# Eleven products of zeros less on TensorE: between the memory stage and the second experts

## The chip, the cores and the metric

The kernel runs on all 8 NeuronCores of one Trainium2 chip. Each core takes 4 of the 32 sequences, which is 128 tokens of 256 features, and runs the same program on them; the cores don't talk to each other. The metric is the device time in microseconds of the slowest core. Before the change three runs took 402.29, 403.59 and 399.15 us, so the median is 402.29 us.

## The reference, cut to what matters

The reference is a stack of twelve residual blocks, each of the form `x = x + block(layernorm(x))`. Two of them and the norm between them matter here:

```python
def _layernorm(x, axis=-1, eps=1e-05):
    m = jnp.mean(x, axis=axis, keepdims=True)
    v = jnp.var(x, axis=axis, keepdims=True)
    return (x - m) / jnp.sqrt(v + eps)
...
    x = x + _L2_attn_ref(_layernorm(x, axis=-1), L2_attn_W_in, L2_attn_W_gate, L2_attn_b_gate, L2_attn_rms_w, L2_attn_W_out)
    x = x + _L2_ffn_ref(_layernorm(x, axis=-1), L2_ffn_gate_w, L2_ffn_w13, L2_ffn_w2, L2_ffn_sw13, L2_ffn_sw2)
```

`_L2_attn_ref` is a recurrent memory: the features go through one matrix, then through four gates, a scan over the 32 steps of a sequence, a root-mean-square norm over each of 4 heads of 64 features, a tanh, a gate, and an output matrix. `_L2_ffn_ref` is a layer of 16 experts of width 176 with a router that keeps the best 6 of them for each token, and a shared expert of width 352 beside them. The changed instructions multiply zeros by zeros and their results are read by nobody; what is computed is the same with and without them.

## The kernel before, in words

Each of the twelve blocks is a class with one method for each engine, and the program of an engine is the methods of that engine one after another, in the order x0, a0, f0, x1, s1, a1, f1, x2, m2, f2, x3, a3, q3. Nothing is scheduled at run time: an engine works through its own list and waits on semaphores. Weights come in through SyncE's queue (SP), whose list is written in the order in which TensorE takes them; the three rings of buffers hold several tiles ahead (7 for the experts' weights, ring_stream).

The three stages around the change are these.

m2, `NormedMemory` (the recurrent memory). TensorE transposes the normed features, multiplies by the first matrix, then by the gates' matrix (32 products of 128 columns, out of m_xp), and does two units of work for a later stage while the gates open and VectorE scans (`fill_tensor` with "m2.gates", the lines 727, 730, 395 and 737). Then a chain follows that goes from engine to engine: the mean squares of each head (L1371, TensorE), plus epsilon (L1437, VectorE), to the power -1/2 (L1417, GpSimd), spread over the features by TensorE (L1377, 8 instructions out of m_inverse_roots), multiplied in (L1439, VectorE), tanh (L1409, ScalarE), gated (L1444, VectorE, m_og) and multiplied by the output matrix (L1385, TensorE, 4 instructions out of w_m2out). Between L1377 and L1385 TensorE also adds the residual into the sum (`carry`, L1642, 2 instructions).

The norm of f2, `LayerNorm`: statistics on VectorE (L109, L111, L113), the power on GpSimd (L123), the normed features on VectorE (L117, xn), two transposes on TensorE (L137), and a copy to SBUF on ScalarE (L149, xnT).

f2, `Experts` for the second time (width 352 in 9 groups, 8 for the 16 experts by two and one for the shared expert). TensorE multiplies by the router (w_r, 4 instructions at L395 with 16 columns), and VectorE turns the logits into weights by a chain of 16 small operations and then multiplies the first group by them (L1322, f_h). Meanwhile TensorE does the gate and up products of groups 0 and 1 (8 instructions of 128x352 each, at L395 out of ring_stream), with the residual in between (L1642). From the first transposes of f_h on (L1198) it runs through the groups in turn: gate and up products of the next group, three transposes, six products for the way down (L1205).

Into the gaps of these chains the kernel issues products of a tile of zeros by itself (128x512, bf16) that write into a bank which is free at the time. The helper is `warm`, at L1646, and its instructions carry line 1649. A norm issues them ahead of its waits when it was made with `counts`:

```python
    def warm(self, pe, n, bank):

        for _ in range(n):
            pe.matmul(self.PS[:, bank, :], self.zeros[:, 0:P], self.zeros[:, :], start=True, stop=True)
...
        if self.counts:
            g.warm(pe, self.counts[0], self.bank)
            pe.wait_ge(s["aggr"], 3 * k + 1)
            g.warm(pe, self.counts[1], self.bank)
            pe.wait_ge(s["aggr"], 3 * k + 3)
            g.warm(pe, self.counts[2], self.bank)
            pe.wait_ge(s["rstd"], k + 1)
            g.warm(pe, self.counts[3], self.bank)
        pe.wait_ge(s["normed"], k + 1)
```

There are 32 of them in the program: 6 in the norm of x2 and 7 in its waits, 6 in the norm of m2 and 5 in its waits, and 8 in the norm of f2. The first experts, f1, are the same class as f2 and have none.

Of the kernel before, what the change touches and what calls it, by code (L numbers as in the profile page):

```python
# [33 lines left out]
class Feed:  # L34


    def __init__(self, nc, ctx):
        self.slots = {r: ctx.enter_context(nc.sbuf_tensor(f"ring_{r}", [P, n, width], F32)) for r, (n, width) in RINGS.items()}
        self.loaded = {r: [nc.alloc_semaphore(f"{r}{k}_loaded") for k in range(n)] for r, (n, _) in RINGS.items()}
        self.sum = {r: [0] * n for r, (n, _) in RINGS.items()}  # L40
        self.items, self.order, self.groups, self.freed = {r: [] for r in RINGS}, [], {}, {}
        self.nc = nc
# [48 lines left out]
class LayerNorm:  # L91
# [33 lines left out]
    def tensor(self, pe):  # L125
        g, s, k = self.g, self.s, self.k
# [9 lines that stand above are left out]
        for c in range(2):  # L136
            mm = pe.transpose(g.PS[:, 5, c * P:(c + 1) * P], self.xn[:, c * P:(c + 1) * P], g.ident)  # L137
        mm.then_inc(s["turned"], 1)
# [254 lines left out]
def accumulate(pe, out, pairs):  # L393
    for n, (lhsT, rhs) in enumerate(pairs):
        mm = pe.matmul(out, lhsT, rhs, start=(n == 0), stop=(n == len(pairs) - 1))  # L395
    return mm
# [762 lines left out]
class Experts:  # L1159
# [4 lines left out]
    def __init__(self, g, r, name, base, groups, width, spans, E, router, top_p=None, top_k=None):  # L1164
        self.g, self.r, self.name, self.base, self.N, self.width, self.spans = g, r, name, base, groups, width, spans
        self.E, self.router, self.top_p, self.top_k = E, router, top_p, top_k
        self.chunks = [(c, min(P, width - c)) for c in range(0, width, P)]
        self.s, self.ln = g.ex, LayerNorm(g, counts=(3, 2, 2, 1) if r else None)
        self.p = g.scratch(name + "_p", [P, E])
        self.mx, self.ex = g.scratch(name + "_mx", [P, 1]), g.scratch(name + "_ex", [P, E])  # L1170
        self.cmp, self.eq = [g.scratch(name + n, [P, E, E]) for n in ("_cmp", "_eq")]
        self.sg, self.h = [g.scratch(name + n, [P, 2, 512]) for n in ("_sg", "_h")]
        self.hT = g.at_PT[:, :, :].rearrange("p (u c) n -> p u c n", u=2)
        self.kept, self.total = g.adds, g.PS[:, 5, D:2 * D]
        g.adds += 1
        g.total = self.total, (self.s["down"], base + groups), True
# [158 lines left out]
class NormedMemory:  # L1335
# [16 lines left out]
    def tensor(self, pe):  # L1352
        g, s = self.g, self.s
        win, wg, wout = g.w["m2in"], g.w["m2gate"], g.w["m2out"]
        g.feed.wait(pe, "m2")
        g.fill_tensor(pe, "m2.start")
        self.ln.tensor(pe)
        self.ln.wait(pe)
        for m in range(2):
            mm = accumulate(pe, g.PS[:, 0, m * P:(m + 1) * P], [(win[:, c, m * P:(m + 1) * P], g.xnT[:, c, :]) for c in range(2)])  # L1360
        mm.then_inc(s["xprod"], 1)
        pe.wait_ge(s["xkept"], 1)
        for k, gate in enumerate(self.ORDER):
            for m in range(2):
                at = gate * 256 + m * P
                mm = accumulate(pe, g.PS[:, 1 + k, m * P:(m + 1) * P], [(wg[:, c, at:at + P], self.xp[:, c, :]) for c in range(2)])
            mm.then_inc(s["gated"], 1)
        g.fill_tensor(pe, "m2.gates")
        pe.wait_ge(s["squared"], 1)
        for m in range(2):  # L1370
            mm = pe.matmul(g.PS[:, 0, 2 * m:2 * m + 2], self.IG[:, m, :], g.headmean, start=True, stop=True)  # L1371
        mm.then_inc(s["meaned"], 1)
        g.warm(pe, 3, 1)
        pe.wait_ge(s["rooted"], 1)
        for h in range(4):
            at, m = h % 2 * 64, h // 2
            mm = pe.matmul(g.PS[at:at + 64, 0, m * P:(m + 1) * P], self.rn[:, h:h + 1].to_broadcast([P, 64]), g.ident,  # L1377
                           start=True, stop=True)
        mm.then_inc(s["meaned"], 1)
        g.warm(pe, 2, 1)  # L1380
        g.carry(pe, self.total, self.kept)
        pe.wait_ge(s["halved"], 1)
        pe.wait_ge(s["hidden"], 1)
        for c in range(2):
            mm = pe.matmul(self.total, self.OG[:, c, :], wout[:, c, :], start=False, stop=(c == 1))  # L1385
        mm.then_inc(s["product"], 1)
# [662 lines left out]
```

## Time and profile before

The profiled execution took 402.99 us as the runs are timed; its slowest core, core 3, spans 400.8 us from its first to its last instruction, which leaves 2.2 us around the span. It lies 0.7 us above the median of the three runs.

| core | span, us | mean granted TensorE clock |
|---|---|---|
| 0 | 396.1 | 0.891 |
| 1 | 393.1 | 0.886 |
| 2 | 394.8 | 0.891 |
| 3 | 400.8 | 0.873 |
| 4 | 400.6 | 0.871 |
| 5 | 398.3 | 0.884 |
| 6 | 398.4 | 0.859 |
| 7 | 397.8 | 0.875 |

PE is TensorE's products, PEld its loads of weights, DVE VectorE, ACT ScalarE, POOL GpSimd, SP SyncE. L395 is line 395 of the kernel. The granted clock is the share of full speed that the chip gave TensorE: it is either 1.00 (2.4 GHz) or 0.50 (1.2 GHz), and a figure between is the mean of a stretch that holds both. On core 3 the memory stage begins at about 252 us of the span, its output products are at 268 us, and the second experts' groups run from 272 to 310 us.

### The profile page before, as it was taken

What the parts mean: (1) busy time and instruction counts of PE and PEld (TensorE: products, weight loads), DVE (VectorE), ACT (ScalarE), POOL (GpSimd) and SP (SyncE); (2) the same over time, 40 slices, a digit from 0 to 9 for tenths busy, and PEclk for the clock granted to TensorE, in tenths of its full rate; (3) what the DMA queues carried; (4) which work ended last, traced back from release to release, by engine and by line L of the source; (5) the groups of instructions that cost most, each with busy time, mean ns of one, the idle gap of its engine ahead of it and who ended that gap; (6) DMA issues with size and microseconds to landing.
All of it is one profiled execution on the core that took longest, in us unless ns stands there. A gap on an engine that the chain in (4) does not pass through costs nothing.

```text
span 400.8 us, 5130 instructions; the slowest of 8 cores (393.1 to 400.8 us)
## 1 busy us (share of the span) xinstructions
PE 337.2 (84%) x1915; PEld 240.5 (60%) x1915; DVE 154.7 (39%) x339; ACT 137.1 (34%) x368; POOL 42.0 (10%) x49
## 2 busy tenths in 40 slices
PE   2978499989899979779999988888999999967532
PEld 2556268689677634544565756755777877845311
DVE  3720932236444255413142112237851104424345
ACT  1106544411465254312442323333223436510211
POOL 2049950000000110000000000110000000010010
PEclk9978658869999959967999999999999979995955
DMA  6972348947000289403877895304899200000000
GB/s 162 162 217 69 93 124 238 287 121 187 0 2 0 74 263 290 163 1 104 226 249 262 259 276 171 141 2 128 220 286 283 64 0 2 0 0 2 0 0 13
DMA packets 27039, 51.50 MB, mean 128 GB/s; under 512 B 4454, under 2 KB 16456, under 8 KB 26504
## 3 DMA queue, kind: packets, MB, share of 16 engines
q1 hardware_dynamic: 27016, 51.19, 44.5%
q8 instruction: 15, 0.25, 0.2%
q14 instruction: 8, 0.07, 0.1%
HBM read 51.04 MB, written 0.13 MB: 128 GB/s over the span
## 4 chain that ended last, share of the span: by engine, by line
PE 68%; DVE 11%; ACT 7%; DMA 6%; SPq 4%; issue 3%; POOL 1%; POOLq 0%; DVEq 0%; ACTq 0%
PE PS L395 30%; PE PS L1205 5%; DMA f0row<-in_f0row 4%; PE PS L834 3%; SPq L77 3%; PE PS L730 3%; PE PS L727 3%; PE PS L809 2%; DMA ring_wide<-in_x3wide 2%; PE PS L737 2%; PE PS L869 2%; PE PS L903 2%; PE PS L544 2%; PE PS L1078 1%; ACT x_D L750 1%
## 5 line engine op out<-in xcount | busy, mean ns | idle before, releaser
L395 PE MATMUL PS<-ring_stream,xnT 128*128 128x352 f32 (+1 forms) x136 | 54.3, 543 | 0.0
L395 PEld LDWEIGHTS PS<-ring_stream,xnT 128*128 128x128 f32 x136 | 26.3, 197 | 19.6 <-issue 13.3
L123 POOL TENSOR_TENSOR ln_rstd<-ln_var_eps,consts 128x1 f32<-128x1 f32 x13 | 7.2, 550 | 294.6 <-DVE ln_var_eps L113 294.6
L750 ACT ACTIVATE x_D<-PS 64x128 f32<-64x128 f32 x64 | 17.4, 271 | 40.0 <-PE PS L737 23.1
L1205 PE MATMUL PS<-ring_stream,at_PT 128*128 128x256 f32 (+1 forms) x118 | 28.0, 379 | 0.0
L1322 DVE SCALAR_TENSOR_TENSOR f_h<-PS,f_p,f_sg 128x176 f32<-128x176 f32 (+1 forms) x24 | 11.7, 515 | 33.3 <-PE PS L395 33.1
L1001 DVE TENSOR_REDUCE la_nmx<-PS 128x2 f32<-128x514 f32 x16 | 10.9, 682 | 31.9 <-PE PS L834 31.9
L1205 PEld LDWEIGHTS PS<-ring_stream,at_PT 128*128 128x128 f32 (+1 forms) x118 | 21.3, 190 | 2.3
L1241 ACT ACTIVATE f_sg<-PS 128x352 f32<-128x352 f32 (+1 forms) x17 | 9.0, 527 | 32.4 <-PE PS L395 28.6
L730 PE MATMUL PS<-ring_fold 64*96 64x64 f32 x128 | 20.0, 283 | 0.0
L951 ACT ACTIVATE la_P<-PS,la_nmx 128x257 f32<-128x257 f32 x32 | 14.9, 471 | 12.7 <-DVE la_nmx L1001 12.7
L730 PEld LDWEIGHTS PS<-ring_fold 64*96 64x96 f32 x128 | 15.3, 183 | 6.4 <-issue 6.4
L834 PE MATMUL PS<-KVT,la_QT 64*128 64x257 f32 x64 | 18.1, 403 | 0.9 <-ACT la_QT L930 0.7
L727 PE MATMUL PS<-ring_fold 128*64 128x128 f32 x128 | 15.6, 325 | 2.0 <-DMA ring_wide<-in_x3wide 0.9
L395 PE MATMUL PS<-KVK,at_PT 128*128 128x64 f32 x128 | 16.3, 271 | 0.0
L109 DVE BATCH_NORM_STATS2 ln_stats<-PS 128x6 f32<-128x256 f32 x10 | 4.3, 432 | 30.3 <-PE PS L903 9.4
L1248 ACT ACTIVATE at_PT<-PS 128x256 f32<-128x256 f32 (+1 forms) x17 | 8.2, 484 | 22.6 <-PE PS L1198 22.6
L988 DVE TENSOR_TENSOR at_Kbd<-PS,w_qrope 96x512 f32<-96x512 f32 x16 | 9.9, 679 | 15.3 <-PE PS L809 15.3
L395 PEld LDWEIGHTS PS<-KVK,at_PT 128*128 128x128 f32 x128 | 15.5, 192 | 0.2
L347 DVE TENSOR_TENSOR at_Kbd<-PS,consts 128x1024 f32<-128x1024 f32 (+2 forms) x9 | 11.7, 1332 | 5.8 <-PE PS L395 5.8
L834 PEld LDWEIGHTS PS<-KVT,la_QT 64*128 64x128 f32 x64 | 10.7, 186 | 4.2 <-issue 1.2
L869 PE MATMUL PS<-consts,la_P 128*128 128x128 f32 x64 | 10.5, 287 | 1.5 <-ACT la_P L951 1.5
(308 smaller groups left out, 610.1 us busy)
## 6 DMA issues: line engine op xcount, KB each, us to landing
ring_stream<-in_f1stream SPq DMA_DIRECT2D x24, 512.0 KB, 5.6
ring_stream<-in_f2stream SPq DMA_DIRECT2D x18, 352.0 KB, 5.7
ring_stream<-in_x1wide SPq DMA_DIRECT2D x8, 448.0 KB, 8.7
ring_stream<-in_f2stream SPq DMA_DIRECT2D x9, 384.0 KB, 6.1
ring_fold<-in_x1down SPq DMA_DIRECT2D x16, 160.0 KB, 3.3
ring_fold<-in_x3down SPq DMA_DIRECT2D x16, 160.0 KB, 5.5
ring_stream<-in_f0stream SPq DMA_DIRECT2D x4, 512.0 KB, 7.5
ring_wide<-in_x3wide SPq DMA_DIRECT2D x16, 128.0 KB, 4.1
```

The costliest lines, as they stand in the source:

```text
L77: sp.dma_start(dst, src).then_inc(sem, 16)
L347: ins = v.tensor_tensor(self.Kbd[:, m, at:at + nb, :].rearrange("p b (h s) -> p b h s", s=S), k.unsqueeze(2).to_broadcast([R, nb, self.HPC ...
L395: mm = pe.matmul(out, lhsT, rhs, start=(n == 0), stop=(n == len(pairs) - 1))
L727: mm = pe.matmul(ps[h * DC:(h + 1) * DC, self.AT_D:self.AT_D + P], W[:, 256:256 + DC], W[:, 256 + DC + h * P:256 + DC + (h + 1) * P], star ...
L730: mm = pe.matmul(ps[0:HQ, self.AT_C + c * DC:self.AT_C + (c + 1) * DC], W[0:MR, c * HQ:(c + 1) * HQ], W[0:MR, DCQ:DCQ + DC], start=True, s ...
L750: a.activation(self.Dm[at:at + DC, new // 2, h * P:(h + 1) * P], ps[h * DC:(h + 1) * DC, self.AT_D:self.AT_D + P], ACT.Copy)
L834: mm = pe.matmul(g.PS[:, 2 * (w % 2) + r, 0:LC], g.QT[:, b, h:h + 4, :].rearrange("d n s -> d (n s)"), g.KVT[:, b, :], start=True, stop=True)
L869: mm = pe.transpose(g.PS[:, 4 + w % 2, n * P:(n + 1) * P], g.Pr[:, w % 2, r, c * P:(c + 1) * P], g.ident)
L951: ins = a.activation(g.Pr[:, gp, r, :], g.PS[:, 2 * gp + r, 0:LC], ACT.Exp, bias=g.nmx[:, gp, r:r + 1], accum_out=g.lsm[:, b % 2, 2 * gp + ...
L1001: v.tensor_reduce(g.nmx[:, w % 2, :], g.PS[:, 2 * (w % 2):2 * (w % 2) + 2, 0:LC], AXX, ALU.max, negate=True).then_inc(s["mx"], 1)
L1205: mm = pe.matmul(self.total, self.hT[0:cw, n % 2, i, :], w[0:cw, i * D:(i + 1) * D], start=False, stop=(n == self.N - 1 and i == len(self. ...
L1322: ins = v.scalar_tensor_tensor(out=h[:, at], in0=up[:, at], scalar=self.p[:, e:e + 1], in1=sg[:, at], op0=ALU.mult, op1=ALU.mult)
```

## The change

In the norm of f2 the counts (3, 2, 2, 1) go, so its 8 products of zeros go, and with them the three waits of TensorE between them; the wait for the normed features stays. In m2 the wait for the inverse roots keeps 2 of its 3 products, and the 2 products behind the spreading (L1377), ahead of the residual, go. That is 11 instructions of 32.

```diff
@@ -1165,7 +1165,7 @@
-        self.s, self.ln = g.ex, LayerNorm(g, counts=(3, 2, 2, 1) if r else None)
+        self.s, self.ln = g.ex, LayerNorm(g)
@@ -1370,14 +1370,13 @@
         mm.then_inc(s["meaned"], 1)
-        g.warm(pe, 3, 1)
+        g.warm(pe, 2, 1)
         pe.wait_ge(s["rooted"], 1)
...
         mm.then_inc(s["meaned"], 1)
-        g.warm(pe, 2, 1)
         g.carry(pe, self.total, self.kept)
```

## Rows read from the trace of the kernel before

**Rows 1.** The page: busy time by engine, and the granted clock in 40 slices.

```profile
PE 337.2 (84%) x1915; PEld 240.5 (60%) x1915; DVE 154.7 (39%) x339; ACT 137.1 (34%) x368; POOL 42.0 (10%) x49
...
PEclk9978658869999959967999999999999979995955
```

**Rows 2.** The chain that ended last, core 3: start us, us, what.

```profile
252.81 1.29 PE PS L1649 x6
...
277.85 0.72 DVE f_h L1322 x2
```

**Rows 3.** Timeline of TensorE, core 3, 264 to 279 us: start, us, instructions [idle before].

```profile
264.35 0.81 PE L1649 MATMUL PS<-zeros 128*128 128x512 bf16 x3
265.84 0.66 PE L1377 MATMUL PS<-consts,m_inverse_roots 128*64 128x128 f32 x8 [0.68 <-POOL m_inverse_roots L1417]
266.43 0.61 PE L1649 MATMUL PS<-zeros 128*128 128x512 bf16 x2
266.87 0.59 PE L1642 MATMUL PS<-X,consts 128*128 128x256 f32 x2
268.08 1.10 PE L1385 MATMUL PS<-w_m2out,m_og 128*128 128x256 f32 x4 [0.61 <-DVE m_og L1444]
269.02 2.11 PE L1649 MATMUL PS<-zeros 128*128 128x512 bf16 x8
271.31 0.44 PE L137 MATMUL PS<-consts,xn 128*128 128x128 f32 x2 [0.19 <-DVE xn L117]
272.23 0.62 PE L395 MATMUL PS<-w_r,xnT 128*128 128x16 f32 x4 [0.47 <-ACT xnT L149]
272.69 2.61 PE L395 MATMUL PS<-ring_stream,xnT 128*128 128x352 f32 x8
...
278.61 0.55 PE L1198 MATMUL PS<-consts,f_h 128*128 128x128 f32 x3 [0.51 <-DVE f_h L1322]
```

**Rows 4.** Stretches of core 3: length, busy by engine, granted clock, DMA share, GB/s.

```profile
176.00:186.20 10.20, 7.59 (x15) 3.81 (x15) 4.28 (x18) 2.47 (x4) 0.55 (x1) 0.50 0.00 0
...
264.00:272.20 8.20, 6.27 (x34) 2.98 (x33) 2.71 (x8) 1.89 (x7) 1.56 (x2) 1.00 0.00 0
...
278.60:310.00 31.40, 31.39 (x137) 23.24 (x137) 17.11 (x27) 9.63 (x27) 0.00 (x0) 1.00 0.95 264
```

**Rows 5.** Stretches of core 1, around the wait for the inverse roots.

```profile
256.00:259.30 3.30, 2.68 (x21) 1.97 (x19) 0.16 (x1) 1.96 (x10) 1.01 (x1) 1.00 0.00 0
259.30:262.70 3.40, 3.34 (x14) 2.10 (x15) 0.91 (x2) 0.42 (x1) 0.00 (x1) 0.51 0.00 0
```

**Rows 6.** Timeline of TensorE, core 1, in the second of these stretches.

```profile
259.36 1.12 PE L1377 MATMUL PS<-consts,m_inverse_roots 128*64 128x128 f32 x8 [0.68 <-POOL m_inverse_roots L1417]
```

**Rows 7.** Timeline of TensorE, core 3, at the end of a1 and the start of f1.

```profile
170.27 1.06 PE L1642 MATMUL PS<-X,consts 128*128 128x256 f32 x2
...
179.43 0.69 PE L137 MATMUL PS<-consts,xn 128*128 128x128 f32 x2 [2.14 <-DVE xn L117]
180.59 1.02 PE L395 MATMUL PS<-w_r,xnT 128*128 128x8 f32 x4 [0.47 <-ACT xnT L149]
181.47 6.07 PE L395 MATMUL PS<-ring_stream,xnT 128*128 128x512 f32 x8
```

**Rows 8.** Products of f1, core 3, 181.4 to 186.2 and 188 to 195 us: busy, mean ns.

```profile
L395 PE MATMUL PS<-ring_stream,xnT 128*128 128x512 f32 x6 | 5.2, 1042 | 0.0
...
L395 PE MATMUL PS<-ring_stream,xnT 128*128 128x512 f32 x16 | 7.2, 592 | 0.0
```

**Rows 9.** Stretch from f2's last products to the end: cores 1, 2, 3, 5.

```profile
304.40:393.10 88.70, 63.53 (x400) 47.90 (x399) 30.96 (x71) 29.06 (x89) 4.24 (x8) 0.84 0.05 13
...
306.10:394.80 88.70, 63.12 (x399) 47.91 (x399) 30.95 (x71) 29.05 (x89) 4.23 (x8) 0.84 0.05 13
...
310.10:400.80 90.70, 65.72 (x399) 49.29 (x399) 30.97 (x71) 29.09 (x89) 4.24 (x8) 0.80 0.04 11
...
305.50:398.30 92.80, 68.02 (x400) 51.98 (x399) 30.93 (x71) 29.20 (x89) 4.24 (x8) 0.79 0.03 11
```

## The prediction

> **What bounds the kernel now.** I read the page first, then the chain of waits, then TensorE's timeline and the stretches around the change, and last the same stretch on every core. The page [rows 1] shows TensorE busy for 337.2 us, far above VectorE's 154.7, and its granted clock at two levels: full speed (2.4 GHz) and half (1.2 GHz), with a row of nines from f1's first products to f2's last. So a microsecond matters where TensorE is on the chain, and the time of its products hangs on the level.
>
> The chain does list zero products, but those of m2's own norm [rows 2], which stay. Of the eleven that go it lists none: from the mean squares to the output products, and from there to the router, it passes through GpSimd, VectorE and ScalarE. The timeline [rows 3] says the same from TensorE's side: behind its zero products it sits idle for 0.68 us until the inverse roots come, for 0.61 us until m_og comes, and for 0.19 us until xn comes. From 278.6 to 310 us TensorE is busy for 31.39 us of 31.40 at full clock [rows 4]: whatever makes it start late there is passed on to the end in full.
>
> **The change part by part.** *The third product in the wait for the inverse roots, and the two ahead of the residual.* The three take 0.81 us and 0.68 us of idle time follow; L1377 waits for GpSimd either way. The two take 0.61 us; the residual moves up by about 0.4 us into a wait that ends with m_og. Price of the instructions themselves: 0. What covers them is the waits, and if they were not there the eleven would cost 0.2 to 0.3 us each (2.11 us for 8).
>
> *The eight in the norm.* They run from 269.02 to 271.13 us, the transposes start at 271.31 when xn is ready: 0 again. The three waits that go with them stood ahead of nothing but zero products and the wait for xn, which stays. No transfer, no step of SP, POOL, VectorE or ScalarE is moved past another. The ring of weights is given free by TensorE's own products, so its loads move with them.
>
> *The clock.* So the only thing that can be moved is the level. In the 8.2 us from 264.0 to 272.2 TensorE is busy for 6.27 us at full clock [rows 4]; of that 2.11 us, 0.61 us and about 0.3 us are the products that go, so some 3.3 us of work would be left, in pieces with gaps of 0.6 to 2.1 us between. Does the clock survive that? The trace has two rows close to it. On core 1 the clock was at half for 3.4 us from 259.3 on, right behind the wait for the inverse roots, after a stretch in which TensorE had been busy for 2.68 us of 3.30 with three zero products in it [rows 5]; core 2 does the same. And f1, which is entered through a norm without zero products, starts with the clock at half from 176.0 to 186.2 us, with 2.14 us of idle time ahead of its transposes [rows 4, 7]. The changed f2 is entered just so. Against it speaks that six of eight cores keep the full clock through the same wait today. I take it that the clock falls on most cores, somewhere between L1377 and the transposes, and rises again in f2's first products as in f1.
>
> The Trainium skill speaks against a fall. Its page TensorE: Matmul & The Clock Gate (HAM oscillation — how this bites in real kernels) puts the loss of the clock down to waits in which TensorE does nothing at all between bursts of products, and by it the clock would hold here, since the longest such wait would be the 2.1 us of the norm: the sum would be 0 and not what follows. The trace agrees with it in part only: core 1 lost its clock behind a wait of 0.68 us [rows 6].
>
> *What a fall costs.* Take half clock from the output products on. L1385 is four products of 256 columns; two of them take 0.59 us at full clock and 1.06 at half [rows 3, 7], so +0.9. The transposes: 0.44 to 0.69, +0.25. From the router's products to the first of group 0 it is 0.46 us (272.23 to 272.69) and in f1 at half 0.88 (180.59 to 181.47), +0.4. Gate and up of group 0: a product of 512 columns takes 592 ns at full and 1042 ns at half [rows 8], 450 ns more; for 352 columns 0.31 us, times eight +2.5. Sum +4.05. Off that goes the 0.51 us for which TensorE waits for f_h today [rows 3]. The routing chain, which ends with f_h [rows 2], starts 0.9 + 0.25 + 0.4 = 1.55 us late; TensorE is later than that, so it sets the time. That gives +3.5 us at the first transposes of f_h. Ends: 0 if the clock holds; if it is at half from L1377 on (1.12 us against 0.66, [rows 3, 6]) and through gate and up of group 1 and the residual as well, +0.45, +2.5 and +0.45 more, +6.9. I take +3.5, nearest to f1's row, where the rise comes while group 0 is in work.
>
> *What comes back behind f2.* The same instructions from f2's last products to the end take 88.7 us on cores 1 and 2, 90.7 on core 3 and 92.8 on core 5, with the mean clock at 0.84 on the first two and 0.80 and 0.79 on the others [rows 9]; cores 0 and 7 are like the first, cores 4 and 6 nearer the last: the difference is only when the clock falls and rises against the work. If all cores rise in f2's first products, they leave f2 at a like distance from their last rise, and their tails should be alike. Which tail that is no row shows. Cores 1 and 2, the two whose clock rose last in m2, have the short one, as half of the cores do, so I take the short one: for core 3, the slowest, 90.7 becomes 88.7, -2.0 us. Ends: -2.0 and +2.1 (core 5's 92.8).
>
> *Sum on the slowest core.* 0 for the instructions, +3.5 for the clock, -2.0 for the tail: +1.5 us. Against the profiled execution's 402.99 us that is 404.5; that execution lies 0.7 us above the median, so against the median 402.29 it is 403.8.
>
> **The rivals.** About 1% is what a measurement of this kernel can tell from no change: 398.3 and 406.3 us are the bounds.
>
> *The clock holds.* All removed work stands in waits, six of eight cores keep the clock through m2's wait today, and the skill's rule points there. Against it: f1's entry and core 1. Time: 402.3.
>
> *The tail is not given back: slower.* The clock falls on all cores as above, but the slowest core comes out of f2 at a distance that gives it its old tail or the long one. Place: the fills at the start of x3 and behind, where the falls of the long tails lie. Price: +3.5 with the old tail, 405.8; +5.6 with core 5's, 407.9. It decides once the late start of f2 and the change of the tail sum to more than 4.0 us on the latest core. For it: three of eight cores have a tail of over 91 us now. Against it: the even distance after a common rise.
>
> *The clock holds on the slowest core and its tail is short by luck.* Then it is -2.0, 400.3. Nothing in the rows goes to 1% faster than the median, apart from the spread of the runs (399.15 is the fastest).
>
> **How the numbers follow.** Forecast, a fall with the tail given back: 0.47, at 403.8. Clock holds: 0.22, at 402.3. Tail not given back: 0.24, of which most lies above 406.3. Clock holds with a short tail: 0.07. The range reaches from the last of these to the long tail, 400.0 to 408.0, and leaves out the +6.9 of a clock that is at half through both groups. Faster by over 1%: 0.03, from the spread of runs on top of a short tail. Within 1%: 0.75. Slower: 0.22.
>
> **What would show it.** Right, by the line numbers of before: the zero products fall from 32 to 21 and none stand between L1385 and L137; L1385 and L137 follow their releasers as now; the granted clock of most cores reads 0.50 somewhere between L1377 and the end of group 0; the idle time ahead of the first transposes of f_h is gone, and these start 3 to 4 us later after the output products than now (10.5 us, 268.08 to 278.61); from there to f2's end it is 31.4 us as before; the tails of the cores lie closer together, near 88.7. Wrong: 1.00 on all cores through the stage (the clock holds); a fall with less than 2 us of delay (the price of a fall is off); tails of over 91 us on the cores with the latest f2 (not given back).

## The result, and the profile after

The changed kernel takes 409.4 us (median of 4 runs, 408.45 to 414.65) against 402.94 us for the kernel before (4 runs, 399.15 to 410.68). The ratio is 1.0173, with a 95% interval of 1.0135 to 1.0212: it is slower, whether by 2% stays open, and the time lies above the range that was given. The ratios, and the medians given with the experiments, leave out runs of a second, slower state into which either kernel can fall.

The profiled execution took 409.99 us. Its slowest core is core 0 with a span of 407.8 us, 7.0 us above core 3's 400.8 us before. The page has TensorE busy for 5 us more with eleven products fewer, and no longer an unbroken row of nines in the clock between f1 and the end of f2 (compare [rows 1]):

```profile
PE 342.3 (84%) x1904; PEld 245.3 (60%) x1904; DVE 154.8 (38%) x339; ACT 137.3 (34%) x368; POOL 42.3 (10%) x49
...
PEclk9878559779999759859999998957999659998956
```

The timeline of TensorE on core 0 of the changed kernel, the same steps as [rows 3] (lines are one less than before behind L1380, so the output products are L1384 and the residual L1641):

```profile
264.67 0.96 PE L1371 MATMUL PS<-consts,m_ig 128*128 128x2 f32 x4
265.49 1.01 PE L1648 MATMUL PS<-zeros 128*128 128x512 bf16 x2
266.98 1.12 PE L1377 MATMUL PS<-consts,m_inverse_roots 128*64 128x128 f32 x8 [0.48 <-POOL m_inverse_roots L1416]
268.03 1.22 PE L1641 MATMUL PS<-X,consts 128*128 128x256 f32 x2
269.68 2.04 PE L1384 MATMUL PS<-w_m2out,m_og 128*128 128x256 f32 x4 [0.43 <-DVE m_og L1443]
273.86 0.69 PE L137 MATMUL PS<-consts,xn 128*128 128x128 f32 x2 [2.14 <-DVE xn L117]
275.02 1.03 PE L395 MATMUL PS<-w_r,xnT 128*128 128x16 f32 x4 [0.47 <-ACT xnT L149]
275.90 5.04 PE L395 MATMUL PS<-ring_stream,xnT 128*128 128x352 f32 x8
280.73 0.75 PE L1641 MATMUL PS<-X,consts 128*128 128x256 f32 x2
...
283.68 0.49 PE L1198 MATMUL PS<-consts,f_h 128*128 128x128 f32 x3
```

Each step still starts when the engine named in its bracket is done, as before. What is longer is the work itself: the output products 2.04 us for 1.10, group 0 of the experts 4.83 us from its start to the residual (275.90 to 280.73) for 2.45 (272.69 to 275.14), and the bracket at the first transposes of f_h is gone, because TensorE is now the late one. The residual of before, on core 3:

```profile
275.14 0.59 PE L1642 MATMUL PS<-X,consts 128*128 128x256 f32 x2
```

Stretches of core 0 of the changed kernel (length, busy time of PE, PEld, DVE, ACT and POOL, granted clock, DMA share, GB/s):

```profile
264.00:281.00 17.00, 13.48 (x40) 8.26 (x40) 6.85 (x24) 3.85 (x10) 1.56 (x2) 0.50 0.07 19
281.10:315.00 33.90, 33.90 (x148) 24.92 (x146) 17.83 (x29) 10.09 (x28) 0.00 (x0) 1.00 0.92 259
315.10:318.50 3.40, 3.40 (x31) 2.86 (x31) 1.65 (x5) 1.09 (x5) 0.55 (x1) 1.00 0.26 79
318.60:335.60 17.00, 16.53 (x79) 15.00 (x78) 0.00 (x0) 5.10 (x23) 0.00 (x0) 0.50 0.08 22
315.10:407.80 92.70, 67.94 (x399) 51.93 (x399) 30.96 (x71) 29.21 (x89) 4.25 (x8) 0.79 0.03 9
```

The clock is at half from 264 to 281 us, through the rest of m2 and f2's first group, and a second time for 17 us from 3.5 us behind f2's last product on, in the units of work at the start of x3. The last row is the tail, the time from f2's last product to the end: 92.7 us, the long kind of [rows 9]. Below, a fall is a change of the clock from full to half, and a rise one from half to full.

The 7.0 us between the two slowest cores split so. Up to the gates' first product in m2: 256.49 to 256.90 us, +0.4. From there to the output products: 11.59 to 12.78, +1.2. From these to the first transposes of f_h: 10.53 (268.08 to 278.61) to 14.00 (269.68 to 283.68), +3.5. From there to f2's last product -0.1. The tail: 90.7 to 92.8, +2.0. The first 0.4 us, and 0.7 of the 1.2 us, are not the change's doing: on core 0 the clock fell at 264.0 us, in units of work ahead of the first product that went, and up to there both kernels do the same.

The other cores show that the rest was no accident of one core. On all eight the clock is at half from m2 into group 0, and from the gates' first product to f2's last it takes 56.6 to 58.2 us (53.6 on six cores and 54.4 on two before). Seven of eight tails are long, 92.8 us on six and 94.8 on one. The eighth is short, on core 2. The same two stretches, from the rise of the clock in f2 to f2's last product and from there to the end, on core 1 of the changed kernel:

```profile
275.20:309.40 34.20, 34.20 (x150) 25.16 (x148) 18.23 (x31) 10.10 (x28) 0.00 (x0) 1.00 0.89 257
...
309.40:402.20 92.80, 67.99 (x400) 51.94 (x399) 30.96 (x71) 29.20 (x89) 4.24 (x8) 0.79 0.04 10
```

and on core 2 of the changed kernel, with the full clock that it keeps for 9.3 us more between them:

```profile
276.90:311.80 34.90, 34.90 (x152) 25.57 (x153) 19.37 (x37) 10.10 (x28) 0.00 (x0) 1.00 0.93 258
311.90:321.20 9.30, 8.90 (x77) 7.63 (x76) 1.59 (x5) 4.66 (x22) 0.55 (x1) 1.00 0.28 84
311.80:400.50 88.70, 63.11 (x399) 47.87 (x399) 30.97 (x71) 29.09 (x89) 4.25 (x8) 0.84 0.04 11
```

Core 2 rose 34.9 us ahead of f2's last product and core 1 34.2 us. That 0.7 us should be worth 4 us was the question for the experiments, besides which of the two edits costs what.

### The profile page after: what moved, and what is told of

The parts are those of the page before. It is cut to its first block, busy times and chain, and to the rows that moved or that the text cites. A ratio compares the mean times of both kernels' runs of the same rounds, so it can differ in the third digit from the quotient of the medians.

```text
span 407.8 us, 5108 instructions; the slowest of 8 cores (400.4 to 407.8 us)
## 1 busy us (share of the span) xinstructions
PE 342.3 (84%) x1904; PEld 245.3 (60%) x1904; DVE 154.8 (38%) x339; ACT 137.3 (34%) x368; POOL 42.3 (10%) x49
## 4 chain that ended last, share of the span: by engine, by line
PE 71%; DVE 10%; ACT 6%; DMA 5%; SPq 4%; issue 3%; POOL 1%; POOLq 0%; DVEq 0%; ACTq 0%
PE PS L395 32%; PE PS L1205 5%; PE PS L730 4%; SPq L77 3%; PE PS L834 3%; DMA f0row<-in_f0row 3%; PE PS L727 3%; PE PS L737 2%; PE PS L809 2%; DMA ring_wide<-in_x3wide 2%; PE PS L869 2%; PE PS L903 2%; PE PS L1078 1%; PE PS L544 1%; PE PS L1198 1%
## 5 line engine op out<-in xcount | busy, mean ns | idle before, releaser
L395 PE MATMUL PS<-ring_stream,xnT 128*128 128x352 f32 (+1 forms) x136 | 56.7, 563 | 0.0
L395 PEld LDWEIGHTS PS<-ring_stream,xnT 128*128 128x128 f32 x136 | 27.4, 206 | 20.4 <-issue 14.7
L1322 DVE SCALAR_TENSOR_TENSOR f_h<-PS,f_p,f_sg 128x176 f32<-128x176 f32 (+1 forms) x24 | 11.7, 515 | 35.0 <-PE PS L395 34.9
L1241 ACT ACTIVATE f_sg<-PS 128x352 f32<-128x352 f32 (+1 forms) x17 | 9.0, 527 | 34.9 <-PE PS L395 31.2
L395 PE MATMUL PS<-fold_C,ring_wide 96*128 96x64 f32 x64 | 12.7, 331 | 0.0
```

What stands on the lines that cost most here:

```text
L1322: ins = v.scalar_tensor_tensor(out=h[:, at], in0=up[:, at], scalar=self.p[:, e:e + 1], in1=sg[:, at], op0=ALU.mult, op1=ALU.mult)
```

## The experiments

**One edit alone: the norm.** Only the eight products of f2's norm go.

```diff
-        self.s, self.ln = g.ex, LayerNorm(g, counts=(3, 2, 2, 1) if r else None)
+        self.s, self.ln = g.ex, LayerNorm(g)
```

> The eight products of f2's norm are gone; the three in m2's waits stay. Theory A, the granted clock follows the work that TensorE is given: the clock keeps the full level through m2's wait on most cores as before, and falls later, between the output products (L1385) and the first experts' products; from the gates' first product in m2 to the first transposes of f_h it takes 23.3 to 25 us (22.1 before, 25.8 with the whole change), so about two thirds of the delay come from these eight alone. Theory B, the three in m2's waits are what held the clock: no more than 0.3 us of delay here.

From the gates' first product to the first transposes of f_h it took 23.1 us on three cores, 24.5 to 24.6 on three and 25.4 on two: three cores lie a little below what was expected and two a little above. The ratio to the kernel before was 1.0095 (1.0041 to 1.0150). Stretches of core 3, from L1377 to the transposes and from there to the end of group 0:

```profile
264.70:270.40 5.70, 2.96 (x18) 1.77 (x18) 2.55 (x7) 0.42 (x1) 0.55 (x1) 1.00 0.00 0
270.50:277.20 6.70, 6.23 (x14) 4.05 (x14) 4.24 (x17) 2.35 (x4) 0.00 (x0) 0.50 0.16 53
```

As theory A had it, the clock comes through m2 at full on six cores and falls later, on core 3 at the transposes. On the two cores with 25.4 us it had fallen behind m2's wait as well, as it did on two cores before; on the three with 23.1 us it was at half for 3.4 us only.

**The other edit alone: the waits of m2.** The norm keeps its eight products.

```diff
-        g.warm(pe, 3, 1)
+        g.warm(pe, 2, 1)
...
-        g.warm(pe, 2, 1)
         g.carry(pe, self.total, self.kept)
```

> The three products in m2's waits are gone; the eight in f2's norm stay. Theory A: the clock falls behind the wait for the inverse roots or behind the output products on most cores, but the eight products that follow bring it back before the experts' products; from the gates' first product to the first transposes of f_h 23.2 to 24.1 us (22.1 before, 25.8 with the whole change), and the experts' products at full clock. Theory B: the whole delay, 25.8 us, and group 0 at half clock.

It took 23.2 to 24.0 us on all eight cores. The times of this run give no ratio. Timeline of TensorE, core 0:

```profile
265.94 2.04 PE L1384 MATMUL PS<-w_m2out,m_og 128*128 128x256 f32 x4 [0.43 <-DVE m_og L1443]
267.77 2.85 PE L1648 MATMUL PS<-zeros 128*128 128x512 bf16 x8
...
271.78 2.61 PE L395 MATMUL PS<-ring_stream,xnT 128*128 128x352 f32 x8
```

The output products are at half clock (2.04 us), the eight zero products bring the full clock back in their midst, and group 0 is at full (2.61 us). So either group of products is missed: the three hold the clock in m2's chain on most cores, the eight repair it where they don't.

**The same instructions with little work.** The eleven are put back, 16 columns wide, with all waits.

```diff
+    def tiny(self, pe, n, bank):
+
+        for _ in range(n):
+            pe.matmul(self.PS[:, bank, 0:16], self.zeros[:, 0:P], self.zeros[:, 0:16], start=True, stop=True)
```

> All 32 zero products and all waits are in their old places, but the eleven are 16 columns wide in place of 512. Theory A, it is the work and not the instructions or the order of the waits: as with the whole change, 25 to 26 us from the gates' first product to the first transposes of f_h, half clock in group 0, about 409 us. Theory B, the waits or the presence of an instruction on TensorE's queue do it: as before the change, 22.1 us and about 403 us.

25.2 to 25.8 us on seven cores and 26.8 on core 0, as with the whole change, and half clock in group 0. Timeline of core 1:

```profile
264.61 0.27 PE L1657 MATMUL PS<-zeros 128*128 128x16 bf16 x3
...
268.98 4.90 PE L396 MATMUL PS<-ring_stream,xnT 128*128 128x352 f32 x8
```

So neither the waits nor the presence of an instruction hold the clock; the work does. The time was less clear: 407.6 us is the median, but the ratio 1.0046 (0.9962 to 1.0131) doesn't tell it from the kernel before. In its profile four of eight tails are short.

**More work at the start of x3.** The whole change, and a zero product behind each of the eight units there.

```diff
         for n in range(first, end):
             self.folds[name].unit_tensor(pe, n)
+            if point == "x3.start":
+                self.warm(pe, 1, 2)
```

> The whole change, and one zero product (128x512) behind each of the eight units of work that TensorE does at the start of x3. It tests the tail. Theory A, the tail from f2's last product to the end is 92.8 us in place of 88.7 because the clock is at half for 17 us in these units: the clock stays at full there, the eight products cost about 0.2 us each (1.7 us), and the tail is 86 to 89 us on all cores, the time 403 to 405 us. Theory B, the tail is long because x3's loads come late after a late f2: the tail stays at 92.8 us or grows to 94.5, the time 409 to 411 us.

Both theories missed. The ratio was 1.0371 (1.0223 to 1.0518) and the tails 103 to 106 us. Stretches of core 1:

```profile
308.00:328.30 20.30, 19.09 (x143) 15.45 (x144) 3.03 (x7) 10.05 (x38) 0.55 (x1) 1.00 0.16 41
328.40:366.00 37.60, 37.04 (x133) 29.38 (x132) 9.33 (x22) 12.00 (x38) 0.00 (x0) 0.50 0.00 0
308.00:411.00 103.00, 79.06 (x407) 58.88 (x407) 31.26 (x71) 29.38 (x89) 4.24 (x8) 0.71 0.04 10
```

The clock stays at full through the units, as theory A wanted. Then it falls just behind the first wait for the exponentials of x3's heads and is not given back for 37.6 us, until the heads are done. In the kernel before, the heads run at full clock. So where the clock falls counts for more than whether it does: in the changed kernel the fall in m2 lasted until 3 to 5 us into group 0's products, here the fall at the start of the heads lasted as long as the heads.

**The distance from the rise.** The whole change, and two or four zero products in the midst of f2, where TensorE is busy throughout.

```diff
+            if self.name == "f2" and n == 4:
+                g.warm(pe, 2, 6)
             turn(n)
```

> The whole change, and two zero products (0.43 us) more in the midst of f2's groups, where TensorE is busy throughout, so that they can only make it later. In the changed kernel six cores ended f2 34.2 us after their clock had last risen and had a tail of 92.8 us, one ended it 34.9 us after and had 88.7 us. Theory A, this distance decides the tail: 34.6 us on those cores, and their tail drops to 88.7 us, so the stage gets 0.4 us longer and the whole 3.6 us shorter, 405 to 406 us. Theory B, a late f2 makes x3's loads late or the tail is long for another reason: 92.8 us stays, the whole is 0.4 us longer, 409 to 410 us.

Seven of eight cores had a tail of 88.7 us, the eighth 91.3. Stretches of core 3, from the rise to f2's last product and the tail:

```profile
275.40:310.20 34.80, 34.80 (x153) 25.46 (x151) 18.53 (x33) 10.10 (x28) 0.00 (x0) 1.00 0.93 250
...
310.20:399.00 88.80, 63.55 (x400) 47.92 (x399) 30.94 (x71) 29.09 (x89) 4.24 (x8) 0.84 0.04 13
```

Work that does nothing, added where it can only delay, takes 4 us off the tail. The time could not be told from either kernel: 406.5 us is the median, the ratio 1.0149 with an interval of 0.9984 to 1.0314. With four in place of two:

> As the run before it, with four zero products (0.86 us) in the midst of f2's groups. Theory A: f2 ends 35.1 us after the rise, where three cores of other runs had tails of 90.7 to 91.3 us, so 90.7 to 91.3 us on the cores that had 92.8 us. Theory B: 92.8 us.

Stretches of core 0, the same two:

```profile
273.20:308.30 35.10, 35.10 (x154) 25.53 (x152) 18.27 (x32) 10.09 (x28) 0.00 (x0) 1.00 0.82 252
...
308.30:399.60 91.30, 66.55 (x400) 51.09 (x399) 30.95 (x71) 29.16 (x89) 4.24 (x8) 0.79 0.03 10
```

Five cores had 91.2 to 91.3 us, two 90.7, one 88.7, so theory A held on seven of eight. The time of this run (ratio 1.0396) says nothing of it: core 1 came into m2 12 to 18 us later than the others, for a reason ahead of the change that was not followed up.

The forty cores of the five profiles with a rise in f2 and an unchanged x3 (the whole change, the norm alone, the small products, these two) fall into steps, all but one tail of 94.8 us. The distance is worked out from the trace's changes of the clock and the end of f2's last product:

| from the rise to f2's last product, us | cores | the clock falls again behind it, us | at half for, us | tail, us |
|---|---|---|---|---|
| 33.8 to 34.35 | 16 | 3.2 to 3.7 | 17.1 | 92.7 to 93.0, one 94.8 |
| 34.4 to 34.95 | 13 | 9.4 to 9.95 | 6.8 | 88.7 to 88.9 |
| 35.1 | 4 | 9.2 to 9.3 | 6.8, and 10.2 later | 90.7 |
| 35.15 to 35.75 | 7 | 5.2 to 5.8 | 13.7 | 91.2 to 91.3 |

The third column goes with the tail in the kernel before as well, where six of eight cores had no rise in m2 or f2 at all: the next fall came 9.5 to 9.9 us behind f2's last product on the four cores with 88.7 us, 9.3 on core 3 with 90.7, 6.8 on core 6 with 91.7, and 3.2 to 3.4 on cores 4 and 5 with 92.7. So a tail can be read from where the next falls come; the distance from the rise tells it where there was a rise in f2. Why the next fall comes where it does, no run here shows.

**Fed through.** The kernel before, with the eight products at the start of x3 and three more in the first wait of its heads, where the clock had fallen.

```diff
+            if w == 0 and self.rope is None:
+                g.warm(pe, 3, 7)
             turn(w)
```

> The kernel before the change, with one zero product behind each of the eight units at the start of x3 and three in x3's first wait for the exponentials. With the eight alone, on top of the change, the clock came through the units at full and fell in that first wait, to stay at half for 37 us of x3's heads. Theory A: with the three it stays at full from f2 through x3's heads, the tail is 86 to 88 us on all cores (88.7 to 92.8 in the kernel before), the time 398 to 400.5 us, which would beat both kernels. Theory B, the clock that isn't lost in the units is lost a little later in the heads whatever fills the first wait: a tail of 95 us or more, over 405 us.

All tails are 87.0 to 88.5 us. Stretches of core 0, from f2's end to beyond the heads, and the tail:

```profile
308.00:355.00 47.00, 42.50 (x290) 33.89 (x289) 13.73 (x34) 21.96 (x76) 1.10 (x2) 1.00 0.06 16
308.00:396.50 88.50, 64.14 (x411) 47.54 (x410) 30.99 (x71) 29.10 (x89) 4.24 (x8) 0.86 0.04 10
```

The clock stays at full for 47 us behind f2. The tail is not shorter than a short one before (the products cost time, and the clock falls later, in a3), but it no longer depends on how a core comes out of f2. The median is 400.5 us against 403.6 for the kernel before on the same chip, the ratio 0.9947 (0.9888 to 1.0005): likely faster, not proven.

**The change without the lottery of the tail.** The whole change on top of that.

> The change together with the eleven zero products of the run called keep in x3 (eight behind its units, three in its first wait). There every core had a tail of 87.0 to 88.5 us, so what is left is the price of the change at the start of f2 alone. Theory A: the clock falls in m2 as with the change, f2 ends 56.6 to 57.3 us after the gates' first product (53.6 to 54.4 in keep), the tail is 87 to 89 us on all cores, and the time is 403 to 405 us, 2.5 to 4 us above keep and 4 to 6 us below the changed kernel. Theory B, a late f2 gives a long tail whatever x3 is fed: tails of 92 us or more, over 408 us.

On all eight cores f2 ends 56.4 to 58.2 us after the gates' first product, and the tails are 88.3 to 88.6 us. Stretches of core 1, the half clock around the change, the full one behind f2, and the tail:

```profile
264.30:277.80 13.50, 10.39 (x28) 6.33 (x29) 6.17 (x21) 2.76 (x5) 0.56 (x2) 0.50 0.06 18
...
312.20:359.70 47.50, 42.63 (x291) 34.02 (x291) 13.73 (x34) 22.31 (x76) 1.21 (x3) 1.00 0.07 20
312.20:400.80 88.60, 64.33 (x411) 47.76 (x410) 30.99 (x71) 29.15 (x89) 4.24 (x8) 0.85 0.04 13
```

The median is 402.8 us, the ratio to the kernel before 1.0022 (0.9987 to 1.0057). Against the run without the change that is 0.75% (1.0022 over 0.9947), 3.0 us: the price of the change at the start of f2, without the tail. The two intervals together leave 0.1 to 1.4% for it, an estimate. The median lies 0.2 us below what was expected. A late f2 does not make a long tail by itself.

**A fourth product in m2's wait.** On top of the fed-through kernel.

```diff
-        g.warm(pe, 3, 1)
+        g.warm(pe, 4, 1)
```

> The run called keep with a fourth zero product in m2's wait for the inverse roots (TensorE was idle for 0.68 us behind the third). In keep the clock still fell behind that wait on five of eight cores, which cost each 0.5 to 0.8 us. Theory A: it falls on none or nearly none, f2 ends 53.6 us after the gates' first product on all, the inverse roots are spread no later than 9.4 us after it, and the time is 0 to 0.8 us below keep's 400.5 us. Theory B, one more product changes nothing in whether the clock falls there: three cores or more still at 54.4 us.

Seven of eight cores end f2 after 53.6 to 53.7 us with the clock at full throughout; on core 1 it had fallen earlier, 8.0 us after the gates' first product, and it took 54.3 us. Stretches of core 0:

```profile
252.00:305.50 53.50, 51.25 (x259) 36.92 (x259) 26.27 (x58) 17.55 (x51) 2.29 (x3) 1.00 0.60 169
...
305.60:394.00 88.40, 64.29 (x410) 47.60 (x410) 30.98 (x71) 29.14 (x89) 4.25 (x8) 0.85 0.04 11
```

The median is 399.2 us, the ratio 0.9943 (0.9869 to 1.0017). So the direction opposite to the change, more zero products and at two more places, gives the lowest median seen, but the interval still holds 1. That the fourth product holds the clock in this wait is likely and not shown: without it the clock fell there on five of eight cores of the fed-through kernel and on two of the kernel before, one profile each.

## Why the prediction was wrong

*The instructions cost nothing: right.* Every step behind the removed products starts at its releaser, as before.

*The clock falls on most cores: right.* It fell on all eight. Over all profiles, group 0 holds 2.8 us or more at half clock on each of the 56 cores that lack the eight products at full width (the changed kernel, the norm alone, the small products, more work in x3, both shifts, and the change on the fed-through kernel), and none on the 32 cores that have them. The rule of the Trainium skill that was weighed against this (TensorE: Matmul & The Clock Gate, HAM oscillation) would have had it hold. The runs do not agree: on core 1 of the changed kernel the clock fell at 261.5 us, at the end of a wait of 0.90 us, the longest since m2's first product, and was still at half in group 0.

```profile
261.55 1.12 PE L1377 MATMUL PS<-consts,m_inverse_roots 128*64 128x128 f32 x8 [0.90 <-POOL m_inverse_roots L1416]
```

Another section of that page of the Trainium skill (TensorE: Matmul & The Clock Gate, A second HAM failure mode: psum-queue depth-cycling) tells of a clock that oscillates from short idle times between groups of products. That fits the fall on core 1, but not the one at the start of x3 on core 0, ahead of which TensorE is listed as busy for all 3.40 us from f2's last product on.

*The price in f2, +3.5 us: right in its parts, short in the whole.* From the output products to the first transposes of f_h it was +3.5 us on the slowest core, and +2.6 to +3.25 on the others. Term by term on the slowest: output products +0.94 (+0.9 forecast), transposes +0.25 (+0.25), router to group 0 +0.42 (+0.4), group 0 +2.38 (+2.5), the wait for f_h gone (-0.51). What was left out is a fall ahead of L1377: 1.2 us on core 0, where the clock fell already in the units of work ahead of the chain, and 0.5 us on the cores where it fell behind the wait. The upper end held 0.45 us of it; the value taken did not, and the range left that end out.

*The tail given back, -2.0 us: wrong, and this is the step that failed.* On the slowest core the tail was 2.0 us longer in place of 2.0 us shorter. That is 4.0 us of the 5.5 by which the two profiled executions differ more (7.0) than was forecast (1.5). The idea behind it held: after a common rise the cores do come out of f2 nearly alike, 34.0 to 34.35 us behind it on seven of eight. The choice of which tail that gives did not. It was made by the two cores whose clock had risen in m2, but these rose 41.7 us ahead of f2's end and not 34, and by the share of short tails among cores that had no rise there at all. Neither says what 34.2 us gives, and the edge at 34.4 us, which moves the tail by 4 us, lay in no row. The range, unlike the value taken, did hold the long tail: 402.29 + 3.5 + 2.1 = 407.9 us, under its end of 408.0. What carried the time past it is the fall ahead of L1377, with which the same sum comes to 407.9 + 1.2 = 409.1, against 409.4 measured. Of these 1.2 us, 0.7 were the chance of core 0; the 0.5 us of the other cores alone give 408.4.

*The rival on the other side* was the one that came: the tail not given back, 405.8 with the old tail and 407.9 with core 5's. It had its place and its mechanism right, and 0.24 as its chance. The rows, with a short tail on four cores and a longer one on four, gave little reason to put it at half the chance of the forecast. Its times are low by the same fall ahead of L1377.

## What to carry to other kernels

Products of zeros that stand in waits cost nothing and can still be load-bearing: ask of them not what they delay but what level the clock has in the work behind them. In these runs a fall of the clock cost as much as the work that was done until the clock came back, so its place decides, and a shift of tenths of a microsecond upstream can move it across a step worth 4 us. Where a stage's time comes in steps by core, read on every core where the clock changed ahead of the stage and in it before choosing one of the steps, and keep all of them in the forecast until then.

## What the runs showed of the hardware that was not expected

TensorE can be listed as busy for 37.04 us of 37.60 and stay at half clock throughout (the run with more work at the start of x3), while the same heads run at full clock when they are entered so. The Trainium skill (TensorE: Matmul & The Clock Gate, What's actually happening) has activity release the throttle. Here the busy time of a row did not tell the level, and the same instructions kept either level for tens of microseconds.

A product of zeros serves as work for the clock: the eight as they stood brought it back in the midst of the norm, and the small ones in their place did not.

The granted clock has a third level beside the two that the kernel before shows. In the run in which m2's three products alone were gone, cores 6 and 7 were granted 0.81 from 275 us on, wherever they were not at half, and took 38.2 us from the first transposes of f_h to f2's last product in place of 31.5; cores 4 and 5 of the same die had 1.00 there. No run here shows what brings it. Core 6:

```profile
275.10:313.30 38.20, 38.20 (x139) 27.42 (x141) 17.10 (x27) 9.62 (x27) 0.00 (x0) 0.81 0.88 226
```
